# x and the output in DRAM as 128 long rows in place of one block per chunk

**Profiler page.** The page is one execution under the profiler, slowest core; times in us unless marked ns, Lnnn a source line. Parts: engine busy times, 40 slices in busy tenths (PEclk is TensorE's granted clock), DMA queues, the critical chain, the costliest instruction groups (busy, mean ns, idle before and its releaser), DMA issues.

```text
span 161.0 us, 1634 instructions; the slowest of 8 cores (158.8 to 161.0 us)
## 1 busy us (share of the span) xinstructions
PE 127.2 (79%) x528; PEld 55.1 (34%) x528; DVE 126.0 (78%) x136; ACT 126.9 (79%) x172; POOL 7.9 (5%) x30
## 2 busy tenths in 40 slices
PE   6360988799889596999799859999999999986000
PEld 2000423235233242545254325535434444432000
DVE  0529489999999999999999999999999999300000
ACT  3042399989999969799899957999999999997000
POOL 4284000000000000000000000000000000000000
PEclk9999999999999999999999987999999999999555
DMA  5999999999999999999999999999999999999960
GB/s 139 248 310 318 330 337 346 327 330 349 312 339 312 337 350 324 340 357 429 362 231 228 322 265 427 402 355 352 340 348 330 350 343 360 352 352 365 343 234 26
DMA packets 6199, 51.59 MB, mean 321 GB/s; under 512 B 688, under 2 KB 816, under 8 KB 3376
## 3 DMA queue, kind: packets, MB, share of 16 engines
q1 hardware_dynamic: 6192, 51.50, 95.7%
HBM read 25.81 MB, written 25.69 MB: 320 GB/s over the span
## 4 chain that ended last, share of the span: by engine, by line
DVE 37%; ACT 22%; issue 15%; DMA 8%; PE 8%; SPq 1%; DVEq 0%; ACTq 0%
DVE s_sb L438 36%; ACT ps L363 12%; DMA x_sb<-x 8%; ACT x_sb L369 8%; PE ps L501 6%; PE ps L489 2%; ACT r_sb L343 1%; DVE s_sb L426 1%; ACT s_sb L353 1%; SPq L258 1%; SPq L265 0%; DVEq L445 0%; ACTq L362 0%
## 5 line engine op out<-in xcount | busy, mean ns | idle before, releaser
L438 DVE SCALAR_TENSOR_TENSOR s_sb<-r_sb,const_sb,s_sb 128x770 f32<-128x770 f32 (+11 forms) x112 | 118.8, 1123 | 7.9 <-ACT s_sb L353 4.4
L501 PE MATMUL ps<-s_sb,w_sb 128*128 128x392 f32 x256 | 95.8, 516 | 8.1 <-DVE s_sb L438 5.2
L501 PEld LDWEIGHTS ps<-s_sb,w_sb 128*128 128x128 f32 x256 | 45.7, 192 | 58.7 <-ACT ps L363 17.4
L363 ACT ACTIVATE ps<-x_sb,work_sb 128x784 f32<-128x784 f32 (+1 forms) x72 | 64.5, 896 | 0.0
L369 ACT ACTIVATE x_sb<-ps 128x784 f32<-128x784 f32 (+1 forms) x72 | 56.4, 800 | 4.4 <-PE ps L501 4.4
L489 PE MATMUL ps<-x_sb,const_sb 128*32 128x392 f32 x256 | 27.5, 544 | 10.8 <-DMA x_sb<-x 10.8
L343 ACT ACTIVATE r_sb<-ps,work_sb 128x784 f32<-128x784 f32 (+1 forms) x18 | 17.0, 946 | 13.9 <-PE ps L489 13.4
L489 PEld LDWEIGHTS ps<-x_sb,const_sb 128*32 128x32 f32 x256 | 6.8, 114 | 28.8 <-issue 15.2
L353 ACT ACTIVATE s_sb<-r_sb,work_sb,const_sb 128x784 f32<-128x784 f32 (+2 forms) x7 | 7.9, 1132 | 0.2
L426 DVE TENSOR_SCALAR s_sb<-r_sb,const_sb,work_sb 128x784 f32<-128x784 f32 (+2 forms) x7 | 5.2, 741 | 0.0
L508 PE MATMUL ps<-s_sb 1*128 1x512 bf16 x8 | 3.6, 626 | 1.4 <-POOL s_sb L294 1.4
(11 more groups left out here) (28 smaller groups left out, 5.9 us busy)
## 6 DMA issues: line engine op xcount, KB each, us to landing
x_sb<-x SPq DMA_DIRECT2D x14, 1568.0 KB, 37.2
out<-x_sb SPq DMA_DIRECT2D x16, 784.0 KB, 20.5
out<-x_sb SPq DMA_DIRECT2D x8, 1568.0 KB, 27.7
x_sb<-x SPq DMA_DIRECT2D x4, 784.0 KB, 10.3
const_sb<-consts SPq DMA_DIRECT2D x1, 117.5 KB, 2.9
```

The source lines that it names most:

```text
L363: nc.scalar.activation(pair(t), by_bank(on_chip(c, k, k + 1)), ACT.Identity, bias=bias4[:, k:k + 1]).then_inc(seeded, 1)
L438: nc.vector.scalar_tensor_tensor(dst, rows(r_rows(image, lo + dr, hi + dr), dc), tap_column(dr, dc), dst, ALU.mult, ALU.add).then_inc(done, 1)
L501: last = nc.tensor.matmul(bank(t, h), w2_sb[:, k * P:(k + 1) * P], s_of(c, h * HALF, (h + 1) * HALF), start=False, stop=True, skip_group_c ...
```

**Old kernel.**

| | before |
|---|---|
| time, median of 2 runs | 162.43 us (162.08 to 162.77) |
| the profiled execution's own time | 162.71 us |
| its span on the slowest core | 161.0 us (all cores: 158.8 to 161.0) |
| TensorE, VectorE, ScalarE busy | 127.2, 126.0, 126.9 us |
| mean DMA rate of the core | 321 GB/s (51.59 MB) |
| read from and written to DRAM | 25.81 and 25.69 MB |

**Computes.**

```python
h = relu(bn1(group_conv1x1(x, w1, b1)))     # 8 groups, 512 -> 128 channels
h = channel_shuffle(h, 8)
h = bn3(bn2(depthwise3x3(h, dw_w, dw_b)))   # 128 channels, SAME padding
h = bn4(group_conv1x1(h, w2, b2))           # 8 groups, 128 -> 512 channels
return relu(x + h)
```

**Modification.** Each of the 128 partitions gets one row of 200,704 bytes in DRAM that holds its data of all 18 chunks one after another. A chunk is a stretch of columns of these rows, so its 128 pieces lie 200,704 bytes apart; before, a chunk was one block in which the pieces follow each other. Loads, stores, their sizes, order and waits stay as they are. The host fills and reads the new layout.

```diff
         def dram(buf, c, lo=0, hi=KC):
 
-            whole = buf[first_pixel(c) * C:(first_pixel(c) + pixels(c)) * C].rearrange("(p f) -> p f", p=P)
-            return whole[:, lo * pixels(c):hi * pixels(c)]
+            rows = buf.rearrange("(p f) -> p f", p=P)
+            at = first_pixel(c) * KC
+            return rows[:, at + lo * pixels(c):at + hi * pixels(c)]
...
-        chunks = [x_cores[core, first_pixel(c):first_pixel(c) + pixels(c)].transpose(2, 1, 0).reshape(-1)
+        chunks = [x_cores[core, first_pixel(c):first_pixel(c) + pixels(c)].transpose(2, 1, 0).reshape(P, -1)
                   for c in range(N_CHUNKS)]
-        in_maps.append({"x": np.concatenate(chunks), "consts": consts})
+        in_maps.append({"x": np.concatenate(chunks, axis=1).reshape(-1), "consts": consts})
...
-        flat = np.asarray(result.results[core]["out"]).reshape(-1)
+        rows = np.asarray(result.results[core]["out"]).reshape(P, -1)
         for c in range(N_CHUNKS):
-            part = flat[first_pixel(c) * C:(first_pixel(c) + pixels(c)) * C]
+            part = rows[:, first_pixel(c) * KC:(first_pixel(c) + pixels(c)) * KC]
```

**Estimate beforehand.** The prediction took DMA traffic to bound the kernel, with ScalarE close behind. It summed 162.4 us + 0 for the packets + 0.6 us for a slightly worse spread of addresses to 163.0 us, range 159.0 to 168.5 us.

**Outcome.** Change in run time: +0.78%.

The changed kernel takes 163.68 us (median of 14 runs, 162.75 to 165.15), the kernel before 162.42 us (median of 13, 161.41 to 163.71). The ratio is 1.0078, with a 95% interval of 1.0047 to 1.0108: slower by 1.26 us, a small loss that is clear of the noise. The profiled execution took 163.47 us; its span is 161.7 us on the slowest core, core 0.

What follows compares the result with a forecast made beforehand.

Steps and rivals of the forecast that it cites:

- The side: Whole kernel: 163.0 us after 162.4 us, so slightly slower; chance of slower by over 2% 0.29, within 2% 0.51.
- What bounds the kernel: Where the change acts: DMA traffic bounds, its one hardware queue busy for 95.7% of the span, ScalarE close behind.
- No packet and no byte changes: All loads and stores: the change removes no byte and no packet, so the packets add 0 to 162.4 us.
- Half stores already skip from piece to piece at 346 to 356 GB/s, so gaps cost nothing visible: Stretch from 104 to 148 us, taken as full of half stores: its rate shows that gaps in themselves cost nothing visible.
- A slightly worse spread of addresses: DMA traffic: addresses spread slightly worse over the memory, adding 0.6 us.
- The way to a slower end, 170 us, by collisions at one large pitch: About 150 us of traffic: pieces at one large pitch collide in memory, rate falls 5%, costing 7.5 us; no own chance.

Runs made afterwards that it cites:

- rows per image: Against the kernel before: x and the output each laid as one block of 128 rows of 50,176 bytes per image; 161.61 us against 160.67, ratio 1.0062.

**Why the prediction held, and which step of it was wrong.**

The prediction was 163.0 us, a loss of 0.6 us, with a range of 159.0 to 168.5 us; measured were 163.68 us and a loss of 1.26 us, ratio 1.0078 (1.0047 to 1.0108). On another chip the same pair gave 1.0047 (1.0025 to 1.0068). The side was right and the range held; the term for the loss was about half of what was measured, and the reason given for so small a loss was wrong.

- **What bounds the kernel.** The prediction took DMA traffic to be the bound, with ScalarE close behind. That held: packets and bytes stayed the same, ScalarE ended at about 148 us both times, the last store went out at 148.4 and 148.6 us in the mean of the eight cores, and a rate of loads that was about 2% lower came out at the end as time.
- **No packet and no byte changes.** Right: 6,199 packets and 51.59 MB both times.
- **Half stores already skip from piece to piece at 346 to 356 GB/s, so gaps cost nothing visible.** This step failed. With the old blocks left as they were and only 4,096 unused bytes put behind each piece, the kernel took 161.72 us against 160.30, 1.0080 (1.0058 to 1.0102): the gap alone costs all that the change costs. The argument carried a rate of stores over to loads. For stores the trace bears it out, though the stretch from 104 to 130 us isn't full of half stores. The packets of the kernel before from 104 to 112 us and from 120 to 130 us (core 4), and of the changed kernel from 104 to 112 us (core 0):

```profile
DMA packets 254, 2.82 MB, mean 353 GB/s; under 512 B 29, under 2 KB 29, under 8 KB 29
...
DMA packets 603, 3.43 MB, mean 343 GB/s; under 512 B 66, under 2 KB 66, under 8 KB 594
...
DMA packets 259, 2.87 MB, mean 359 GB/s; under 512 B 30, under 2 KB 30, under 8 KB 30
```

Up to 112 us nearly all bytes are in pieces of 12,544 bytes, stores of whole chunks: 353 GB/s while the pieces adjoined, 359 when they no longer did. From 120 us on half stores move, in pieces of 6,272 bytes. So in these rows stores show no loss of rate, and about loads, whose pieces all adjoined before the change, the stretch says nothing; it was the loads whose rate fell, from 309.6 to 303.0 GB/s between 4 and 27 us.
- **"A slightly worse spread of addresses", 0.6 us.** The sign was right, the mechanism not, and as no row stood behind the 0.6 us, the right sign was in part luck. Two other pitches, 213,248 bytes with the old start addresses modulo 4,096 and the power of two 262,144, cost 1.0086 and 1.0084, no more than the gap; neither the low address bits nor the distance sets the loss. Measured for this term were 1.26 us.
- **The way to a slower end, 170 us, by collisions at one large pitch.** It didn't happen: even with a pitch of 262,144 bytes the median was only 1.19 us above that of the kernel before. (The stated range ended at 168.5 us and so left this way out.) The DMA: Bandwidth & Descriptors page of the Trainium skill, section Latency and other measured facts, reports, for copies between DRAM tensors, 207 GB/s at a row pitch of 512 KiB, 164 at 2 MiB and 103 at 4 MiB, full rate again after 4 KiB more of pitch, and a contiguous layout as the other cure. At the smaller pitches tried here, up to 262,144 bytes, the runs show no such drop, and no other pitch brought back the time of the contiguous block.

The main cause of the measured loss: the 128 pieces of a chunk no longer adjoin in DRAM. It is shown by the gap alone (1.0080, mean span of the cores +1.00 us) and by other distances, 24,832 to 262,144 bytes, which cost 1.005 to 1.009 in no order.

How the loss comes about is seen in the loads, with less certainty. Between 4 and 27 us their rate was 309.6 GB/s before and 303.0 after the change (means of eight cores), and on another chip 317.2 with x in blocks and 310.0 to 314.8 with x in long rows, while the stretches from 104 to 148 us are alike. For the change, the deficit up to 52 us is 0.21 MB, which is worth 0.6 us of the 0.71 us by which the mean spans of the two profiled executions differ. But each of these is one execution, and the kernel before alone ranged from 309.6 to 319.1 GB/s between two chips. The output's layout costs time as well: with the output alone in long rows the mean span grew by 0.41 us, with x alone by 0.26 us, and the kernel before, timed once more in the same way, by 0.04 us.

Open is why the memory is slower on pieces that don't adjoin; no run looked inside it. Open, too, is why the change itself costs 0.52 us in the mean span while rows per image on the same chip cost 0.97 us, and why the loss with the output alone shows in no stretch: stores of whole chunks kept their rate.

**What to carry to other kernels.**

Where DMA traffic bounds the kernel at over 300 GB/s per core on all eight cores, lay what one DMA moves out as one block, so that the pieces of neighbouring partitions adjoin; here that was worth 0.5 to 0.9% of the whole time, and neither padding the rows nor another pitch gave it back. Before concluding from a row of the profile that something is free, see from the packet sizes which traffic the row holds, and whether the change touches other traffic: here a row of stores was right for stores and said nothing of loads. Compare rates from profiles of one chip only, and let the times of many executions decide. With a loss under 1% on eight cores, the mean of all cores' spans told layouts apart that the slowest core's time could not.

**What the runs showed of the hardware that was not expected.**

A gap of a third of a piece costs as much as a pitch of a quarter megabyte: 1.0080 and 1.0084.

With the new layout, neighbouring cores end further apart. The view of all cores of the changed kernel, on the second chip (span in us, granted TensorE clock):

```profile
core 0: 160.1 us, clock 0.964
core 1: 157.5 us, clock 0.972
core 2: 157.9 us, clock 0.966
core 3: 159.7 us, clock 0.969
core 4: 160.1 us, clock 0.957
core 5: 157.1 us, clock 0.972
core 6: 158.0 us, clock 0.970
core 7: 160.0 us, clock 0.949
```

And of the kernel before, from its repeated run on a third chip:

```profile
core 0: 157.5 us, clock 0.953
core 1: 156.5 us, clock 0.956
core 2: 157.4 us, clock 0.970
core 3: 157.5 us, clock 0.949
core 4: 158.2 us, clock 0.958
core 5: 156.8 us, clock 0.967
core 6: 156.9 us, clock 0.953
core 7: 157.5 us, clock 0.973
```

Cores 0 and 1, 2 and 3, and so on, split into an early and a late one, 1.8 to 3.0 us apart with the long rows and 0.1 to 1.4 us with the blocks. Over all executions the mean distance within these pairs is 1.70 and 1.80 us for the changed kernel on two chips, and 0.97 to 1.29 us for the kernel before. Since the metric is the slowest core, this adds to the loss: on that chip the largest span grew by 0.81 us, the mean by 0.52. With only the 4,096-byte gap added the distance within the pairs grew from 0.97 to 1.47 us, with 12,288 bytes to 1.27, with x alone in long rows from 1.08 to 1.53; with the two padded pitches it was 1.11 and 1.29 us, against 1.08, and with rows of 50,176 bytes per image 1.41 against 1.29. So not every layout with gaps does it clearly. HBM Reference in the Trainium skill, section Specifications (TRN2), says that the two cores of a pair share their memory's bandwidth, about 358 GB/s for each. The rates here, 354 to 356 GB/s in the mean of eight cores from 130 to 148 us in most of the profiles, agree with it. Over shorter stretches the rate also lies above it: 398 GB/s in the mean of the eight cores from 72 to 80 us and again from 96 to 104 us in the kernel before. That the late core of a pair loses what the early one takes is not shown.
